# Layer norm folded into the following product, residual sums regrouped, and GpSimd's tensor work moved to VectorE

### What does this kernel compute?

```python
def _layernorm(x, axis=-1, eps=1e-5):
    m = jnp.mean(x, axis=axis, keepdims=True)
    v = jnp.var(x, axis=axis, keepdims=True)
    return (x - m) / jnp.sqrt(v + eps)
...
    # x is (32, 512, 256), adj is (512, 512)
    x = _layernorm(x + _L0_gnn_ref(x, adj, ...), axis=-1)
    x = _layernorm(x + _L1_gnn_ref(x, adj, adj[None], ...), axis=-1)
    x = _layernorm(x + _L2_gnn_ref(x, adj, ...), axis=-1)
    x = _layernorm(x + _L3_gnn_ref(x, adj, ...), axis=-1)
```

### Which lines change?

The weights of layers 2 to 4 are centred once: a product with a matrix of ones gives their column sums (mean), and VectorE takes a 256th of them from each row (centre). The transposes then read the residual t instead of the normed x, and the copy of the product h out of PSUM carries the factor rstd. The norm's own copy for the residual of the next layer is only scaled, in layers 1 to 3; its mean stays in it. In layer 4 the norm is as before. The residual sums take relu(y) plus the residual first and the exponential after. rest2 and the sums of the weights in layer 0 (pT_sum) go from GpSimd to VectorE, rest2 as two pairs of tiles instead of four tiles. The order lists of all engines are new, and so is the choice of PSUM banks.

```diff
+            def centre(r, l):
+
+                dve.wait_ge(*is_ready(("mean", l), r))
+                n = D + 2 * HEADS[l]
+                for k in range(KD):
+                    dve.scalar_tensor_tensor(out=wx[l][:, k, :], in0=bank(("mean", l), r)[:, 0:n], scalar=-1.0 / D,
+                                             in1=wx[l][:, k, :], op0=ALU.mult, op1=ALU.add).then_inc(centred.sem, 1)
...
-                def rest2(r, l, t):
-
-                    _, x1, x2 = at(l, r).parts
-                    gp.wait_ge(L[l].rest1_ready.sem, L[l].rest1_ready.upto(r, t // 2 + 1))
-                    gp.tensor_tensor(flat(x2, t), flat(x1, t), upper(x1, t), ALU.subtract).then_inc(
-                        L[l].rest2_ready.sem, 1)
...
+                def rest2(r, l, q):
+
+                    _, x1, x2 = at(l, r).parts
+                    dve.wait_ge(L[l].rest1_ready.sem, L[l].rest1_ready.upto(r, q + 1))
+                    dve.tensor_tensor(pair(x2, q), pair(x1, q), pair(x1, q).bitcast(BF16)[:, 1::2],
+                                      ALU.subtract).then_inc(L[l].rest2_ready.sem, 1)
+
+                def pT_sum(r, k):
...
+                    dve.tensor_tensor(A_of(r).pT_sum, A_of(r).pT_sum if k else A_of(r).pT[:, 0, :], A_of(r).pT[:, k + 1, :],
+                                      ALU.add).then_inc(pT_summed.sem, 1)
...
                 def residual3(r, l, q, part):
...
-                        dve.wait_ge(ly.elu_steps.sem, ly.elu_steps.upto(r, 2 * n))
-                        dve.scalar_tensor_tensor(out=y, in0=y, scalar=0.0, in1=e, op0=ALU.max,
+                        dve.wait_ge(ly.head_steps.sem, ly.head_steps.upto(r, quotient_step(l, q)))
+                        dve.scalar_tensor_tensor(out=t, in0=y, scalar=0.0, in1=half(st.x, q), op0=ALU.max,
                                                  op1=ALU.add).then_inc(ly.sum1.sem, 1)
                     else:
                         dve.wait_ge(ly.sum1.sem, ly.sum1.upto(r, n))
...
+                        dve.wait_ge(ly.elu_steps.sem, ly.elu_steps.upto(r, 2 * n))
+                        dve.scalar_tensor_tensor(out=t, in0=e, scalar=-1.0, in1=t, op0=ALU.add,
+                                                 op1=ALU.add).then_inc(ly.t_ready.sem, 1)
...
                 def h(r, l, t, part=0):
...
+                    if t == 0:
+                        act.wait_ge(L[l - 1].rstd_ready.sem, L[l - 1].rstd_ready.upto(r, 1))
+                    act.wait_ge(*is_ready(("h", l, t, 0), r))
+                    act.activation(values(l, r)[:, t, 0:n], bank(("h", l, t, 0), r)[:, 0:n], ACT.Copy,
+                                   scale=at(l - 1, r).rstd[:, t:t + 1]).then_inc(done.sem, 1)
...
-                    act.wait_ge(ly.norm_steps.sem, ly.norm_steps.upto(r, 11))
+                    if l < 4:
+                        act.wait_ge(ly.rstd_ready.sem, ly.rstd_ready.upto(r, 1))
+                        for t in range(NT):
+                            act.activation(out[:, t, :], stage_at(l, r).t[:, t, :], ACT.Copy,
+                                           scale=mem.rstd[:, t:t + 1]).then_inc(ly.normed.sem, 1)
+                        return
...
+                def mean(r, l):
+
+                    pe.wait_ge(scored.sem, 4 * l + 8)
+                    products(("mean", l), r, KD, lambda k: ones[:, :], lambda k: wx[l][:, k, :], D + 2 * HEADS[l])
+
                 def xT(r, l):
 
-                    pe.wait_ge(L[l - 1].normed.sem, L[l - 1].normed.upto(r, NT))
-                    src = stage_at(l, r).x
+                    pe.wait_ge(L[l - 1].t_ready.sem, L[l - 1].t_ready.upto(r, 2))
+                    src = stage_at(l - 1, r).t
                     for k in range(KD):
                         transposes(("xT", l, k), r, src, [(t, k) for t in range(NT)])
```

More of the change, by code:

```diff
@@ L51 @@
     "sync": """
[L52 to L55, removed]
@@ new lines @@
+    "vector": """
+        0:score_weights.0.0 0:score_weights.0.1 0:score_weights.1 0:masks.0 0:masks.1 0:adjacency 0:prior_max
+        0:score_weights.2 0:score_weights.3 0:score_weights.4 0:centre.2 0:score.0.0 0:score.0.1 0:wide_weights.0.0
+        0:wide_weights.0.1 0:wide_weights.0.2 0:pT_sum.0 0:pT_sum.1 0:wide_weights.0.3 0:pT_sum.2 0:den 0:divide.0
+        0:divide.1 0:fold.0.0 0:fold.1.0 0:divide.2 0:fold.0.1 0:fold.2.0 0:fold.1.1 0:divide.3 0:fold.2.1 0:fold.3.0
+        0:priorT.0 0:priorT.1 0:priorT.2 0:priorT.3 0:fold.3.1 0:centre.3 0:centre.4 1:score.0.0 1:score.0.1
+        1:wide_weights.0.0 1:wide_weights.0.1 1:wide_weights.0.2 1:pT_sum.0 1:wide_weights.0.3 1:pT_sum.1 1:pT_sum.2
+        0:score.1.0 0:score.1.1 1:den 0:mask.0 0:mask.1 0:mask.2 0:mask.3 1:divide.0 1:fold.0.0 0:sum1.0 1:fold.0.1
+        0:sum1.1 0:sum1.2 0:sum1.3 0:residual1.0.0 0:residual1.1.0 0:residual1.0.1 0:residual1.0.2 0:residual1.1.1
+        0:stats.1.0 0:residual1.1.2 0:stats.1.1 0:stats.1.2 1:divide.1 1:fold.1.0 1:fold.1.1 1:divide.2 1:fold.2.0
+        1:fold.2.1 1:divide.3 1:fold.3.0 1:fold.3.1 0:score.2.0 0:rows.2.0 0:rows.2.1 0:score.2.1 0:score.2.2
+        0:products.2.0 0:products.2.1 0:rest1.2.0 0:rest1.2.1 0:rest2.2.0 0:rest2.2.1 0:T.2.0 0:T.2.1 0:T.2.2 0:T.2.3
+        0:T.2.4 0:combine.2.0.0 0:combine.2.0.1 0:combine.2.0.2 0:combine.2.1.0 0:combine.2.1.1 0:combine.2.1.2
+        0:combine.2.2.0 0:combine.2.2.1 0:combine.2.2.2 0:combine.2.3.0 0:combine.2.3.1 0:combine.2.3.2 0:T.2.5
+        0:combine.2.4.0 0:combine.2.4.1 0:combine.2.4.2 1:score.1.0 0:T.2.6 0:combine.2.5.0 0:combine.2.5.1
+        0:combine.2.5.2 0:T.2.7 0:combine.2.6.0 0:combine.2.6.1 0:combine.2.6.2 0:combine.2.7.0 0:combine.2.7.1
+        0:combine.2.7.2 0:quotient.2.0 0:quotient.2.1 1:score.1.1 1:mask.0 1:mask.1 1:mask.2 0:residual2.0 1:mask.3
+        0:stats.2.0 0:residual2.1 0:stats.2.1 0:stats.2.2 1:sum1.0 1:sum1.1 1:sum1.2 1:residual1.0.0 2:score.0.0
+        1:residual1.0.1 2:score.0.1 1:residual1.0.2 1:sum1.3 1:stats.1.0 1:residual1.1.0 2:wide_weights.0.0
+        2:wide_weights.0.1 2:wide_weights.0.2 2:wide_weights.0.3 2:pT_sum.0 1:residual1.1.1 0:score.3.0 1:residual1.1.2
+        2:pT_sum.1 1:stats.1.1 2:pT_sum.2 1:stats.1.2 0:rows.3.0 2:den 0:rows.3.1 0:score.3.1 0:score.3.2 0:products.3.0
+        0:products.3.1 0:rest1.3.0 0:rest1.3.1 0:rest2.3.0 0:rest2.3.1 0:T.3.0 2:divide.0 0:N.3.0 0:T.3.1 2:fold.0.0
+        1:score.2.0 2:fold.0.1 0:N.3.1 0:combine.3.0.0 2:divide.1 0:combine.3.0.1 2:fold.1.0 0:T.3.2 0:T.3.3
+        0:combine.3.1.0 0:N.3.2 2:divide.2 1:rows.2.0 0:combine.3.1.1 1:rows.2.1 2:fold.2.0 2:fold.1.1 2:fold.2.1
+        0:N.3.3 1:score.2.1 2:divide.3 1:score.2.2 2:fold.3.0 1:products.2.0 0:combine.3.2.0 1:rest1.2.0 2:fold.3.1
+        1:products.2.1 1:T.2.0 1:rest1.2.1 1:T.2.1 0:combine.3.2.1 0:combine.3.3.0 1:rest2.2.0 0:combine.3.3.1 1:T.2.2
+        0:quotient.3.0 1:rest2.2.1 1:T.2.3 0:residual3.3.0.0 0:quotient.3.1 0:residual3.3.0.1 0:residual3.3.1.0
+        0:stats.3.0 0:residual3.3.1.1 0:stats.3.1 0:stats.3.2 1:T.2.4 1:T.2.5 1:combine.2.0.0 1:combine.2.0.1
+        1:combine.2.0.2 1:combine.2.1.0 1:combine.2.1.1 1:combine.2.1.2 1:combine.2.2.0 1:combine.2.2.1 1:combine.2.2.2
+        1:combine.2.3.0 1:combine.2.3.1 1:combine.2.3.2 1:combine.2.4.0 1:combine.2.4.1 1:T.2.6 1:combine.2.4.2
+        1:combine.2.5.0 1:combine.2.5.1 1:combine.2.5.2 1:T.2.7 0:score.4.0 1:combine.2.6.0 1:combine.2.6.1
+        1:combine.2.6.2 1:combine.2.7.0 1:combine.2.7.1 0:rows.4.0 1:combine.2.7.2 0:rows.4.1 1:quotient.2.0 0:score.4.1
+        1:quotient.2.1 0:score.4.2 0:products.4.0 0:products.4.1 0:rest1.4.0 0:rest1.4.1 0:rest2.4.0 0:T.4.0
+        1:residual2.0 0:N.4.0 1:stats.2.0 0:T.4.1 1:residual2.1 0:T.4.2 1:stats.2.1 2:score.1.0 0:T.4.3 2:score.1.1
+        0:rest2.4.1 0:N.4.1 0:N.4.2 0:combine.4.0.0 2:mask.0 0:combine.4.0.1 0:combine.4.1.0 1:stats.2.2 0:combine.4.1.1
+        0:N.4.3 2:mask.1 2:mask.2 0:combine.4.2.0 2:mask.3 0:combine.4.2.1 0:combine.4.3.0 0:combine.4.3.1
+        0:quotient.4.0 0:quotient.4.1 2:sum1.0 0:residual3.4.0.0 0:residual3.4.1.0 0:residual3.4.0.1 2:sum1.1
+        0:stats.4.0 0:residual3.4.1.1 2:sum1.2 0:stats.4.1 0:stats.4.2 2:sum1.3 0:shift.4 2:residual1.0.0
+        2:residual1.0.1 2:residual1.0.2 2:residual1.1.0 2:stats.1.0 3:score.0.0 3:score.0.1 2:residual1.1.1
+        2:residual1.1.2 3:wide_weights.0.0 3:wide_weights.0.1 3:wide_weights.0.2 2:stats.1.1 3:wide_weights.0.3
+        3:pT_sum.0 1:score.3.0 2:stats.1.2 3:pT_sum.1 3:pT_sum.2 1:rows.3.0 1:rows.3.1 1:score.3.1 1:score.3.2
+        1:products.3.0 1:products.3.1 1:rest1.3.0 1:rest1.3.1 1:rest2.3.0 1:rest2.3.1 1:T.3.0 3:den 1:N.3.0 1:T.3.1
+        1:T.3.2 1:N.3.1 3:divide.0 3:divide.1 2:score.2.0 3:fold.0.0 1:T.3.3 3:divide.2 3:fold.0.1 2:rows.2.0
+        1:combine.3.0.0 2:rows.2.1 1:combine.3.0.1 1:combine.3.1.0 1:N.3.2 2:score.2.1 1:combine.3.1.1 2:score.2.2
+        2:products.2.0 2:products.2.1 2:rest1.2.0 2:rest1.2.1 2:rest2.2.0 2:rest2.2.1 2:T.2.0 2:T.2.1 1:combine.3.2.0
```

(112 more changed lines are left out.)

332 lines of the change are left out of this document (112 added, 220 removed).

### Where does the old version spend its time?

How to read it: one execution, slowest core, us unless ns; L and a number is a source line. 1 busy time by engine, 2 the same in 40 slices (tenths; PEclk the granted TensorE clock), 3 DMA queues, 4 the chain that set the end, 5 groups by cost and what they waited for, 6 DMA issues and landing times.

```text
span 597.4 us, 14718 instructions; the slowest of 8 cores (589.8 to 597.4 us)
## 1 busy us (share of the span) xinstructions
PE 514.2 (86%) x6148; PEld 396.4 (66%) x6148; DVE 452.5 (76%) x866; ACT 373.0 (62%) x714; POOL 125.9 (21%) x99
## 2 busy tenths in 40 slices
PE   6999999997999987999899999998879766836860
PEld 2666666456887583868897668786768765735860
DVE  2674545743675897956997999876999996989994
ACT  0460625748746659784668869759867926765624
POOL 1003001003001411100413631110554020405402
PEclk9989999999999998999999999999879897976995
DMA  8711000023101221102101231102123110120201
GB/s 220 221 35 36 1 0 1 0 62 81 39 2 35 72 73 30 46 1 72 38 2 36 91 55 38 37 3 67 42 90 83 46 37 27 47 72 1 75 3 70
DMA packets 18636, 29.67 MB, mean 50 GB/s; under 512 B 5573, under 2 KB 6856, under 8 KB 18570
## 3 DMA queue, kind: packets, MB, share of 16 engines
q1 hardware_dynamic: 15872, 22.42, 13.1%
q0 software_dynamic: 1584, 5.77, 3.0%
q10 hardware_dynamic: 1114, 0.54, 0.4%
HBM read 26.49 MB, written 2.23 MB: 48 GB/s over the span
## 4 chain that ended last, share of the span: by engine, by line
PE 33%; DVE 32%; ACT 15%; issue 7%; DMA 7%; POOL 5%; SPq 0%; ACTq 0%; POOLq 0%; DVEq 0%
PE bank L1371 20%; PE bank L1519 8%; DVE tm L1053 5%; ACT tm L1292 5%; DMA f_rows<-f_dram 4%; DVE nm L1060 3%; DVE bn L1007 2%; DVE regionC L1035 2%; POOL rstd L783 2%; DVE regionC L1043 2%; POOL regionC L790 2%; DMA w<-in_L_gnn_mlp_w_dram 1%; ACT xB L1328 1%; DVE regionA L1035 1%; POOL regionB L790 1%
## 5 line engine op out<-in xcount | busy, mean ns | idle before, releaser
L1292 ACT ACTIVATE tm<-f_rows,steep 128x512 bf16<-128x512 f32 x256 | 161.1, 711 | 35.8 <-DMA f_rows<-f_dram 27.5
L783 POOL TENSOR_TENSOR rstd<-ve,minus_half 128x4 f32<-128x4 f32 x16 | 20.3, 1270 | 177.3 <-DVE ve L1015 177.1
L1519 PE MATMUL bank<-regionB,tm 128*128 128x66 bf16 x1536 | 53.3, 195 | 3.9 <-DVE tm L1053 2.8
L1519 PEld LDWEIGHTS bank<-regionB,tm 128*128 128x128 bf16 x1536 | 51.9, 98 | 7.1 <-DVE tm L1053 3.3
L1053 DVE TENSOR_TENSOR tm<-tm,priorT 128x2048 bf16<-128x2048 bf16 x32 | 39.5, 1250 | 18.7 <-ACT tm L1292 18.7
L790 POOL TENSOR_TENSOR regionC<-regionC 128x520 bf16<-128x520 f32 x24 | 40.2, 1698 | 53.6 <-DVE regionC L1043 53.6
L1519 PE MATMUL bank<-regionC,nm 128*128 128x65 bf16 x1152 | 42.3, 196 | 6.6 <-DVE nm L1060 6.0
L1371 PE MATMUL bank<-regionA 128*128 128x512 f32 x96 | 44.8, 616 | 3.2 <-DVE z L913 3.2
L1519 PE MATMUL bank<-regionC,tm 128*128 128x65 bf16 x1152 | 40.8, 194 | 6.4 <-DVE tm L1053 2.8
L1519 PEld LDWEIGHTS bank<-regionC,nm 128*128 128x128 bf16 x1152 | 39.7, 99 | 9.5 <-DVE nm L1060 7.4
L1053 DVE TENSOR_TENSOR tm<-tm,maskT 128x2048 bf16<-128x2048 bf16 x32 | 44.2, 1387 | 0.6 <-ACT tm L1292 0.6
(11 more groups left out here) (222 smaller groups left out, 1035.9 us busy)
## 6 DMA issues: line engine op xcount, KB each, us to landing
f_rows<-f_dram SPq DMA_DIRECT2D x64, 256.0 KB, 3.9
xB<-in_x_dram POOLq DMA_DIRECT2D x4, 512.0 KB, 4.2
xTA<-in_xT_dram POOLq DMA_DIRECT2D x3, 512.0 KB, 6.7
out_dram<-tC POOLq DMA_DIRECT2D x3, 512.0 KB, 3.4
wx<-in_L_gnn_W_fc_dram SPq DMA_DIRECT2D x2, 512.0 KB, 11.7
tm<-in_adj_dram SPq DMA_DIRECT2D x1, 1024.0 KB, 12.1
xTC<-in_xT_dram SPq DMA_DIRECT2D x2, 256.0 KB, 4.2
w<-in_L_gnn_mlp_w_dram ACTq DMA_DIRECT2D x2, 256.0 KB, 7.9
```

The source lines that it names most:

```text
L783: gp.tensor_tensor(mem.rstd[:, :], mem.ve[:, :], minus_half[:, :], ALU.pow).then_inc(ly.rstd_ready.sem, 1)
L1292: act.activation(tm[tm_slot[r, job]][:, t, :], f1_rows[f1_slot[r, ("f1", l, h)]][:, :], ACT.Relu, scale=STEEP, bias=at(l, r).steep[:, t, h ...
L1519: last = pe.matmul(out[:, t * n:(t + 1) * n], w[:, j, t * P:(t + 1) * P], x, start=(t == 0 and j == 0 and part == 0), stop=(t == NT - 1 an ...
```

### How long did it take before?

| | before |
|---|---|
| median of three runs | 598.0 us (597.34 to 601.51) |
| the profiled execution: its time, its span | 599.24 us, 597.4 us |
| PE busy | 514.2 us (86%) |
| DVE (VectorE) busy | 452.5 us (76%) |
| ACT (ScalarE) busy | 373.0 us (62%) |
| POOL (GpSimd) busy | 125.9 us (21%) |
| chain that ended last | PE 33%, DVE 32%, ACT 15%, issue 7%, DMA 7%, POOL 5% |
| mean granted TensorE clock, core 3 | 0.947 |

### What was predicted before the run?

TensorE bounds until about 420 us, then VectorE's load and waits between engines; after 420 us -8 + 14.5 - 12 - 6 = -11.5 us, before it -3, plus 1.5 for mean products and added sums: -13, from 598.0 to 585 us, range 568 to 603.

### Faster or slower?

Change in run time: -3.5%.

| | before | after |
|---|---|---|
| median | 599.75 us (597.34 to 624.14, 4 runs) | 577.69 us (577.08 to 579.04, 4 runs) |
| ratio to the kernel before | | 0.965, 95% interval 0.960 to 0.970 |
| profiled execution: its time, its span | 599.24 us, 597.4 us | 577.08 us, 575.2 us |
| PE, DVE, ACT, POOL busy | 514.2, 452.5, 373.0, 125.9 us | 511.4, 450.9, 372.0, 27.3 us |
| chain: PE, DVE, ACT, POOL | 33%, 32%, 15%, 5% | 50%, 20%, 13%, 0% |

The account below looks back on a forecast made before the run.

Parts of the forecast that it names:

- Waits at the inner norms, -8 us after 420 us: Transposes start at the residual, not after the scaled copy, 4.75 us earlier per norm; about five norms after 420 us: -8 us.
- The third bf16 part (rest2) made on VectorE, +14.5 us: VectorE's added load after 420 us: rest2 as two pairs a stage, 2.42 us for two, six stages: +14.5 us.
- 12 us from GpSimd's conflicts: After 420 us, VectorE's mask subtractions (1.21 us alone, 2.08 while GpSimd runs) get faster without GpSimd's work: 12 us back.
- 6 us of shorter waits: After 420 us, products waiting 7.5 us for GpSimd's rest2 would wait 2.4 us: 6 us off the path.
- 3 us off before 420 us: In the part bounded by TensorE, savings mostly hide behind another batch's products: only 3 us off.
- Slower, 610 us: VectorE limits the end, conflicts give nothing back, 14.5 us come in full, few waits go: 610 us; slower by over 1%: 0.17.

### Why was the prediction right in its time and wrong in its reason?

The main cause: the gain of 3.5% comes from the new order lists (with the PSUM banks and the grouping of the first layer's residual sums that go with them), together with the code that they were written for. The changed code took 604.5 us in the old lists, those of the kernel before (0.7% slower than that kernel), and 577.7 us in the new ones. Neither part brought anything alone in the old lists: the folded norm 600.1 us, GpSimd's work on VectorE 605.0 us. And the new lists need both: with GpSimd's work back the kernel took 605.3 us. With the transposes waiting for the norm's copies, in new lists that had seven norms of ScalarE moved forward, cores took some 20 us more than in the same lists without this wait.

- **The time.** 585 us was forecast, in a range of 568 to 603; 577.7 was measured. The gain was 3.5% instead of 2.2%. That it came so near is partly luck: the forecast added up what the parts save whatever the order, and in the old order the same parts together saved nothing.
- **Waits at the inner norms, -8 us after 420 us.** The forecast counted about five norms there; the trace of the kernel before has three. It took it that a result ready 4.75 us earlier is used 4.75 us earlier. At the last of the three, TensorE waited 12.8 us for the norm's copies before, and then 1.1 us for ScalarE's copies of the transposes. The changed code in the old lists waited 7.0 us for the residual and then 6.2 us for those copies: the earlier result was lost again at the next reader. In the new lists, where ScalarE's copies of the transposes stand in front of the norm's, it waited 7.1 and 0.3 us. At all three norms together these waits fell from 18.1 to 9.6 us, so the size was right, but only in the new order. With seven norms moved a few steps forward again, TensorE waited 24.0 us instead of 1.3 for the copies of the transposes over the whole kernel, which took 606.2 us.
- **The third bf16 part (rest2) made on VectorE, +14.5 us, against 12 us from GpSimd's conflicts and 6 us of shorter waits.** The balance on VectorE was right: with all of GpSimd's tensor work it was busy 450.9 us (457.5 in the old lists), before 452.5. The mask operations' means fell from 1.387 and 1.367 us to 1.217 and 1.216. The Trainium skill, "SBUF — State Buffer", section "SBUF: two separate sides", says of the ports that VectorE and GpSimd share that they are "an exclusive lock, not a bandwidth split", which the loser waits out. The trace fits this, without proving a lock: the same subtraction has one median with and without GpSimd's work, only its longest falls, from 2.085 to 1.225 us, and that 0.86 us is less than the shortest rest2 on GpSimd, 1.047 us. The 6 us had no ground: GpSimd needs 7.5 us for the four tiles of a stage, but TensorE waited only 0.7 us for them after 420 us in the kernel before (the line below). And the move alone, in the old lists, made the kernel 1.0% slower: there TensorE waited 21.9 us instead of 12.6 for VectorE's masked weights.

```profile
PE bank L1519 <- POOL regionC L790: 0.7, 1, 0.7
```

- **3 us off before 420 us.** The forecast took it that savings there mostly hide behind another batch's products, and that the time is won behind the mark. TensorE's idle time before the mark fell by 7.8 us (25.5 to 17.7), and VectorE did 14.7 us more of its work there. What was called mostly hidden is part of how the end became shorter.
- **The step that failed** is the sum itself: it has no term for the order lists. They were named in the change and taken as no part of it, so that waits and loads were priced as if each engine came to its steps as before. Measured with the changed code in the old and the new lists, this term is 26.8 us, more than the whole gain. It includes the banks and the first layer's residual grouping.
- **Slower, 610 us**, if the conflicts gave nothing back: they did give back. Yet 604.5 us in the old lists shows how near that side was.

Not settled is which differences of the lists make the 26.8 us. The place of ScalarE's copies is needed (28.5 us are lost without it) but not enough: given to five norms of the old lists, it moved the ratio from 1.007 to 1.003 only. At the last inner norm TensorE still waited 3.9 us there for the copies: that list has three of ScalarE's mask steps of another batch between the elu, which the residual needs, and the copies, and the new list has one. In the profiles of the changed code in both lists, the new ones save 17.0 us of TensorE's idle time, and 11.4 us are the same matmuls in less time at a higher granted clock (0.956 instead of 0.937); whether the clock follows from the shorter waits was not tested. The old code was not run in the new lists as a whole.

### What carries over to other kernels?

In this kernel each engine takes its steps in the fixed order of a list, and a result that was ready earlier gained nothing until its readers stood earlier in theirs: redo the order with such a change, and price the two apart by running the new code in the old order. In the new order, put the copy that feeds the next product in front of work that waits for a side result, here the norm's copies behind rstd. Once an order fits tightly, any part undone may cost the whole gain (605.3 us with GpSimd's work back, 606.2 us with seven norms moved forward), so such a run shows that a part is needed, not what it is worth.

### What did the runs show of the hardware that was not expected?

GpSimd and VectorE slow each other, which was expected; by how much was not. VectorE's busy time rose from 450.9 to 485.2 us when GpSimd did work that nobody waited for. On GpSimd, rest2 took 1,047 ns at the shortest and 1,975 ns at the median (128x520, region C, kernel before). Four of its tiles took 5.0 us from 206 us on, where VectorE ran mostly operations with one input tensor, and 7.5 us from 440 us on, where it ran the mask operations and products with two. In the run that made TensorE wait for the norm's copies, 50 of the 72 core spans had a mean granted clock of 0.825 to 0.895, where the changed kernel had 0.956 to 0.970 in its profiled execution.
